# Expert fills and chunk table moved into the drain of an attention phase, first loads reordered, and a threshold's products moved within the next chunk

## The edit

The fill block, the ends of the regions and the chunk table are made by VectorE within steps 64 to 76 of the attention's loop, and SyncE issues the fills in step 66 and steps 74 to 77. The wait for the last weight stores moves from the end of the attention to the start of the experts' loads. The first loads become weights 0, rows 0 and 1, weights 1, rows 2, weights 2. GpSimd numbers the rows of a quad two steps earlier, and takes the last quad's norm in step 66 and not 68. Of the threshold's last products, two move from the end of chunks 32 and 33 to the middle of 33 and 34, and the sums of ties from the middle of 34 and 35 to the middle and the end of 35; VectorE's and ScalarE's parts move with them.

```diff
+def chunk_table(nc, dve, t, c, part):
+
+
+    tt, ts, red, stt = nc.vector.tensor_tensor, nc.vector.tensor_scalar, nc.vector.tensor_reduce, nc.vector.scalar_tensor_tensor
+    numbers = c.iota[:, 0:CHUNKS]
+    all_until = t.until[:, :].unsqueeze(1).broadcast_to([P, CHUNKS, E])
+    if part == 0:
+        tt(t.count[:, :], c.ends[:, :], c.region[:, :], ALU.subtract).then_inc(t.step, 1)
+        dve.wait_ge(t.step, 1)
+        nc.vector.tensor_copy(t.chunks_i[:, :], t.count[:, :]).then_inc(t.step, 1)
+        dve.wait_ge(t.step, 2)
+        ts(t.count[:, :], t.chunks_i[:, :], float(CHUNK - 1), None, ALU.add).then_inc(t.step, 1)
+        dve.wait_ge(t.step, 3)
+        nc.vector.tensor_copy(t.chunks_i[:, :], t.count[:, :]).then_inc(t.step, 1)
+        dve.wait_ge(t.step, 4)
+        nc.vector.tensor_single_scalar(t.chunks_i[:, :], t.chunks_i[:, :], 9, op=ALU.logical_shift_right).then_inc(t.step, 1)
+        dve.wait_ge(t.step, 5)
+        nc.vector.tensor_copy(t.blocks[:, :], t.chunks_i[:, :]).then_inc(t.step, 1)
...
+        ts(c.table[:, 0, :], t.begin[:, :], float(E * REGION), None, ALU.min).then_inc(t.step, 1)
+        ts(c.table[:, 1, :], t.expert[:, :], float(E - 1), None, ALU.min).then_inc(t.step, 1)
+        dve.wait_ge(t.step, 17)
...
+    def fills_at(s):
+
+        n = s - (TILES + 10)
+        return range(2 * n, 2 * n + 2) if 0 <= n < E // 2 else ()
...
+            if s == TILES + 2:
+                sp.wait_ge(fill_ready, 2)
+                sp.dma_start(xe_d[E * REGION:E * REGION + CHUNK, :].rearrange("(p s) w -> p s w", s=CHUNK // P), c.fill[:, :, :]).then_inc(filled, 16)
+            for e in fills_at(s):
+                sp.wait_ge(ends_ready, 2)
+                end = sp.value_load(c.ends_i[0:1, e:e + 1], min_val=0, max_val=E * REGION)
+                sp.dma_start(xe_d[bass.ds(end, CHUNK), :].rearrange("(p s) w -> p s w", s=CHUNK // P), c.fill[:, :, :]).then_inc(filled, 16)
         for par in range(2):
             sp.wait_ge(x1_stored[par], QUADS // 2 * 16)
             sp.wait_ge(ct_stored[par], QUADS // 2 * 16)
-            sp.wait_ge(w_stored[par], 3 * E // 2 * 16)
...
                     pool.wait_ge(h_ready, (g + 1) * QUAD)
-                    nc.gpsimd.iota(rows[g % RR][:, :, :, D].bitcast(I32), pattern=[[2 * P, QUAD], [1, TOPK]], base=2 * P * QUAD * g,
-                                   channel_multiplier=2).then_inc(coded, 1)
                     pool.wait_ge(dest_ready, g + 1)
                     pool.wait_ge(coded, g + 1)
                 for k in range(TOPK):
                     nc.gpsimd.indirect_dma_start(
                         xe_d, bass.IndirectOffsetOnAxis(ap=dest[g % 2][:, k, j:j + 1].bitcast(U32), axis=0),
                         rows[g % RR][:, j, k, :], None).then_inc(scattered[g % RR], 16)
-            if s % QUAD == 0:
-                g1, g2 = s // QUAD + 3, s // QUAD - 2
+            g = quad_at(s + 2, -SCAT % QUAD, SCAT // QUAD + 1)
+            if g is not None:
+                at_least(pool, scattered[g % RR], (g // RR) * 16 * TOPK * QUAD)
+                nc.gpsimd.iota(rows[g % RR][:, :, :, D].bitcast(I32), pattern=[[2 * P, QUAD], [1, TOPK]], base=2 * P * QUAD * g,
+                               channel_multiplier=2).then_inc(coded, 1)
+            if s % QUAD == 0 and s < TILES + 4 or s == TILES + 2:
+                quad = s // QUAD if s != TILES + 2 else QUADS + 1
+                g1, g2 = quad + 3, quad - 2
                 parts = [k for k, g in enumerate((g1, g2)) if 0 <= g < QUADS]
...
+            if s == TILES:
+                nc.vector.memset(c.fill[:, :, 0:D], 0.0).then_inc(fill_ready, 1)
+                nc.vector.memset(c.fill[:, :, D:].bitcast(I32), TOKENS * TOPK).then_inc(fill_ready, 1)
+            if s == TILES + 10:
+                nc.vector.tensor_copy(c.ends[:, :], spots[(QUADS - 1) % 2][:, QUAD, :]).then_inc(ends_ready, 1)
+                nc.vector.tensor_copy(c.ends_i[:, :], spots[(QUADS - 1) % 2][:, QUAD, :]).then_inc(ends_ready, 1)
+                dve.wait_ge(ends_ready, 2)
+            if TILES + 10 <= s < TILES + 13:
+                chunk_table(nc, dve, tab, c, s - TILES - 10)
...
+    made.w_stored = [(w_stored[par], 3 * E // 2 * 16) for par in range(2)]
+    made.table_ready, made.filled = (tab.step, 17), (filled, 16 * (E + 1))
...
-        sp.wait_ge(ends_ready, 1)
-        sp.wait_ge(fill_ready, 2)
-        for e in range(E):
-            end = sp.value_load(ends_i[0:1, e:e + 1], min_val=0, max_val=E * REGION)
-            sp.dma_start(xe_d[bass.ds(end, CHUNK), :].rearrange("(p s) w -> p s w", s=S), fill[:, :, :]).then_inc(filled, 16)
-        sp.dma_start(xe_d[E * REGION:E * REGION + CHUNK, :].rearrange("(p s) w -> p s w", s=S), fill[:, :, :]).then_inc(filled, 16)
-        sp.wait_ge(table_ready, 1)
-        for n in range(WR):
-            load_weights(n)
-        starts = [sp.value_load(table[0:1, 0, n:n + 1], min_val=0, max_val=E * REGION) for n in range(3)]
-        sp.wait_ge(filled, 16 * (E + 1))
+        for sem, value in before.w_stored:
+            sp.wait_ge(sem, value)
+        sp.wait_ge(*before.table_ready)
+        load_weights(0)
+        starts = [sp.value_load(c.table[0:1, 0, n:n + 1], min_val=0, max_val=E * REGION) for n in range(3)]
+        sp.wait_ge(*before.filled)
         for sem, value in before.scattered:
             sp.wait_ge(sem, value)
-        for n in range(3):
-            load_chunk(n, starts[n])
+        load_chunk(0, starts[0])
+        load_chunk(1, starts[1])
+        load_weights(1)
+        load_chunk(2, starts[2])
+        load_weights(2)
...
+        def spread_out(half):
+            act.wait_ge(sums_ready, half + 1)
+            nc.scalar.copy(spread[:, 4 * half:4 * half + 4, :], spare[0:TILES, :].rearrange("p (e q) -> p e q", e=4)).then_inc(spread_ready, 1)
...
+                    if n == FIRST_BIT + BITS + 2:
+                        spread_out(0)
             high_hidden(n, 2)
             high_hidden(n, 3)
-            if n in (FIRST_BIT + BITS + 1, FIRST_BIT + BITS + 2):
-                half = n - (FIRST_BIT + BITS + 1)
-                act.wait_ge(sums_ready, half + 1)
-                nc.scalar.copy(spread[:, 4 * half:4 * half + 4, :], spare[0:TILES, :].rearrange("p (e q) -> p e q", e=4)).then_inc(spread_ready, 1)
+            if n == FIRST_BIT + BITS + 2:
+                spread_out(1)
...
-                if n == FIRST_BIT + BITS:
-                    keep(1)
-                    keep(2)
                 if n == FIRST_BIT + BITS + 1:
-                    keep(4)
+                    keep(3)
...
                 if n == FIRST_BIT + BITS - 1:
                     keep(0)
                 if n == FIRST_BIT + BITS:
-                    keep(3)
+                    keep(1)
+                    keep(2)
+                if n == FIRST_BIT + BITS + 1:
+                    keep(4)
...
-        nc.vector.memset(fill[:, :, 0:D], 0.0).then_inc(fill_ready, 1)
-        nc.vector.memset(fill[:, :, D:].bitcast(I32), TOKENS * TOPK).then_inc(fill_ready, 1)
-        nc.vector.tensor_copy(ends_i[:, :], c.ends[:, :]).then_inc(ends_ready, 1)
         tt(z[:, :], c.m[:, 1, :], c.m[:, 0, :], ALU.subtract).then_inc(diff, 1)
-        tt(count[:, :], c.ends[:, :], c.region[:, :], ALU.subtract).then_inc(table_step, 1)
...
+        def tie_sums(half):
+            pe.wait_ge(tie_ready, 1)
+            pe.wait_ge(ranked, 12)
+            at_least(pe, spread_ready, half)
+            for e in range(4):
+                last = nc.tensor.matmul(spare[0:TILES, e * P:(e + 1) * P], tie[:, 4 * half + e, :], c.ones[:, :], start=True, stop=True)
+            last.then_inc(sums_ready, 1)
...
+            if n == FIRST_BIT + BITS:
+                pe.wait_ge(thr_spread, 1)
+                nc.tensor.transpose(spare[:, 0:P], thr_all[:, :].bitcast(F32), c.ident[:, :]).then_inc(thr_turned, 1)
             if n == FIRST_BIT + BITS + 1:
-                pe.wait_ge(tie_ready, 1)
-            if n in (FIRST_BIT + BITS + 1, FIRST_BIT + BITS + 2):
-                half = n - (FIRST_BIT + BITS + 1)
-                pe.wait_ge(ranked, 12)
-                at_least(pe, spread_ready, half)
-                for e in range(4):
-                    last = nc.tensor.matmul(spare[0:TILES, e * P:(e + 1) * P], tie[:, 4 * half + e, :], c.ones[:, :], start=True, stop=True)
-                last.then_inc(sums_ready, 1)
+                pe.wait_ge(cnt_ready, BITS + 1)
+                pe.wait_ge(ranked, 9)
+                nc.tensor.matmul(spare[:, 0:E], c.ones[:, :], cnt[:, :], start=True, stop=True).then_inc(tot_ready, 1)
+            if n == FIRST_BIT + BITS + 2:
+                tie_sums(0)
...
-        def thresholds(n):
-
-            if n == FIRST_BIT + BITS - 1:
-                pe.wait_ge(thr_spread, 1)
-                nc.tensor.transpose(spare[:, 0:P], thr_all[:, :].bitcast(F32), c.ident[:, :]).then_inc(thr_turned, 1)
-            if n == FIRST_BIT + BITS:
-                pe.wait_ge(cnt_ready, BITS + 1)
```

(55 more changed lines are left out.)

## What the kernel has to compute

```python
x = x + _L0_xattn_ref(_layernorm(x), ctx, ctx, Wq, bq, Wk, bk, Wv, bv, Wo, bo)
x = x + _L0_ffn_ref(_layernorm(x), router_weight, ff_pre_act_weight, gate_weight, ff_post_act_weight)
x = x + _L1_xattn_ref(_layernorm(x), ctx, ctx)
x = x + _L1_ffn_ref(_layernorm(x), ...)
# _L0_ffn_ref
probs = softmax(h @ router_weight.T); topk_probs, selected = top_k(probs, 2)
topk_probs = topk_probs / sum(topk_probs)
# within an expert the assignments are ordered by weight; slots from capacity (2560) on are dropped
keep = slot < capacity
pre = expert_inputs @ ff_pre_act_weight.T; gate = expert_inputs @ gate_weight.T
expert_out = (pre * silu(gate)) @ ff_post_act_weight.T
out[token] += expert_out * kept_weight
```

## Where the time went without the edit

| | |
|---|---|
| median of three runs | 1227.35 us |
| profiled execution, own time | 1229.38 us |
| its span in the trace | 1227.6 us |
| TensorE busy | 1011.1 us (82%) |
| VectorE, ScalarE, GpSimd busy | 831.6, 805.8, 690.4 us |
| TensorE busy in 400 to 420 us | 0.00 us, granted clock 0.50 |
| TensorE busy in 700 to 740 us | 40.00 us, granted clock 1.00 |
| weight load of a chunk, high and low, gate and up (1024 KB), issue to landing | 5.7 us, median of 39 |
| the same for the last product (512 KB), and for the rows (258 KB) | 3.7 us, 3.5 us |

### Profiler output for the unedited kernel

The page is one execution under the profiler, slowest core; times in us unless marked ns, Lnnn a source line. Parts: engine busy times, 40 slices in busy tenths (PEclk is TensorE's granted clock), DMA queues, the critical chain, the costliest instruction groups (busy, mean ns, idle before and its releaser), DMA issues. The chain is left out here.

```text
span 1227.6 us, 30019 instructions
## 1 busy us (share of the span) xinstructions
PE 1011.1 (82%) x9736; PEld 701.1 (57%) x9738; DVE 831.6 (68%) x2418; ACT 805.8 (66%) x1547; POOL 690.4 (56%) x1016
## 2 busy tenths in 40 slices
PE   5998989899873099999999998952999998995366
PEld 2565555565552077888888886741555555553145
DVE  4678888887874166555665565545999999994800
ACT  4797888888762066666666664633888888985032
POOL 5115656465666236666666765566566677433463
PEclk9999999999995599999999998975999999997579
DMA  5355646464537746667666664434335555322420
GB/s 148 97 160 142 187 133 198 127 187 124 149 117 238 279 156 214 206 208 228 231 205 211 226 221 163 151 90 145 93 100 156 152 143 139 86 72 90 135 76 28
DMA packets 157785, 190.69 MB, mean 155 GB/s; under 512 B 17137, under 2 KB 124308, under 8 KB 152640
## 3 DMA queue, kind: packets, MB, share of 16 engines
q1 hardware_dynamic: 146112, 168.57, 45.9%
q0 software_dynamic: 10624, 20.15, 4.9%
q10 hardware_dynamic: 896, 0.08, 0.1%
HBM read 122.32 MB, written 55.66 MB: 145 GB/s over the span
## 5 line engine op out<-in xcount | busy, mean ns | idle before, releaser
L1557 POOL DMA_INDIRECT y<-ex_ys,ex_xe x156 | 154.0, 987 | 130.0 <-ACT ex_ys L1593 92.6
L1638 DVE TENSOR_TENSOR ex_h<-ex_up,ex_sg 128x512 f32<-128x512 f32 x156 | 104.3, 687 | 152.0 <-ACT ex_sg L1606 152.0
L396 POOL DMA_INDIRECT xe<-at_rows,at_dest x128 | 126.7, 990 | 52.2 <-issue 30.2
L1606 ACT ACTIVATE ex_sg<-ex_gp 128x512 f32<-128x512 f32 x156 | 93.5, 601 | 83.7 <-PE ex_up L1912 83.7
L1582 ACT CAST ex_hh<-ex_h 128x512 fp32r<-128x512 f32 x156 | 95.6, 619 | 44.0 <-DVE ex_h L1638 44.0
L1568 POOL TENSOR_TENSOR ex_hl<-ex_h,ex_hh 128x512 fp32r<-128x512 f32 x78 | 99.5, 1309 | 35.8 <-ACT ex_hh L1582 34.5
L1190 PE MATMUL at_sc<-held_km,at_qt 64*64 64x512 f32 x512 | 93.1, 635 | 20.3 <-DVE at_pr L1058 19.1
L625 ACT ACTIVATE at_pr<-at_pr 128x1024 f32<-128x1024 f32 x64 | 68.5, 1070 | 53.4 <-DVE at_pr L520 53.3
L1200 PEld LDWEIGHTS at_pp<-held_ident,at_pr 128*128 128x128 f32 x512 | 55.6, 142 | 66.7 <-ACT at_pr L1129 66.7
L1129 ACT ACTIVATE at_pr<-at_pr 128x1024 f32<-128x1024 f32 x64 | 67.7, 1058 | 34.0 <-DVE at_pr L1058 33.9
L735 PEld LDWEIGHTS at_pp<-held_ident,at_pr 128*128 128x128 f32 x512 | 54.8, 140 | 60.4 <-ACT at_pr L625 47.7
(11 more groups left out here) (325 smaller groups left out, 2817.5 us busy)
## 6 DMA issues: line engine op xcount, KB each, us to landing
ex_wg<-w SPq DMA_DIRECT2D x39, 1024.0 KB, 5.7
ex_wo<-w SPq DMA_DIRECT2D x39, 512.0 KB, 3.7
w<-at_wout SPq DMA_DIRECT2D x24, 512.0 KB
ex_xe<-xe SPq DMA_DIRECT2D x39, 258.0 KB, 3.5
at_vd<-at_vq SPq DMA_DIRECT2D x64, 128.0 KB
at_vd<-in_ctx SPq DMA_DIRECT2D x32, 256.0 KB, 4.9
at_yq<-y SPq DMA_DIRECT2D x16, 512.0 KB, 5.5
rows<-at_rows SPq DMA_DIRECT2D x16, 512.0 KB, 3.0
```

Of the source, the lines that this page charges most:

```text
L396: nc.gpsimd.indirect_dma_start(xe_d, bass.IndirectOffsetOnAxis(ap=dest[g % 2][:, k, j:j + 1].bitcast(U32), axis=0), rows[g % RR][:, j, k, ...
L1557: nc.gpsimd.indirect_dma_start(y_d, bass.IndirectOffsetOnAxis(ap=xe[n % R][:, j, D:].bitcast(U32), axis=0), ys[n % 2][:, j, :], None, boun ...
L1606: nc.scalar.activation(sg[f % 2][:, :], gp[f % 2][:, :], ACT.Silu).then_inc(silu_done, 1)
L1638: tt(h[n % 2][:, f, :], up[f % 2][:, :], sg[f % 2][:, :], ALU.mult).then_inc(h_done, 1)
```

## On the chip

The edit saved 1.6% of the run time.

The changed kernel takes 1207.74 us (median of 4 runs, 1206.34 to 1210.80) against 1227.15 us before (4 runs); the ratio is 0.9843, with a 95% interval of 0.9820 to 0.9866, so about 19 us less. The profiled execution took 1206.97 us against 1229.38 us, its span is 1205.3 us against 1227.6 us: the two profiled executions lie 22.3 us apart, 3 us more than the medians.

The account below looks back on a forecast made before the run. TensorE was held back by late rows of chunk 0 and by waits for VectorE behind the last threshold bit, where its clock also falls. 14 + 5.5 + 1.5 = 21 us gave 1206.4 us, range 1200.5 to 1213.0.

Parts of the forecast that it names:

- first step: Start of the experts: chunk 0's rows queue behind nine fills and 4.5 MB of weights; moving these gives 14 us.
- What would end last in the drain: Attention's end: scatter lands about 406 us, last weight store about 403; first expert transpose at about 411 instead of 425.3.
- Little is given back in the drain: End of the attention: the drain has idle engines, so the moved work costs little there; no figure given.
- The threshold's waits and the clock: Behind the last threshold bit: 5.5 of 6.1 us of TensorE's waiting gone, plus 1.5 us if the clock no longer falls.
- chunks between start and threshold: Expert chunks between the two gains: TensorE runs full there, so both gains reach the end.
- The main term: Start of the experts: first expert transpose at about 411 us instead of 425.3, minus 14 us.

## Looking back

### Why the prediction was right in its sum, and where single steps missed

The prediction gave 1206.4 us; the changed kernel took 1207.7 us, a ratio of 0.9843 (0.9820 to 0.9866).

**The main cause is the order of the first loads.** The prediction's first step said that TensorE starts the experts late because the rows of chunk 0 queue behind 4.5 MB of weights and nine fills, and it took 14 us for the whole. From the exponentials of the last attention tile to the first transpose of an expert chunk the trace shows 69.5 us before and 56.0 after, 13.6 less. With nothing but the new order of loads in the old kernel that time fell to 62.1 us and the kernel by about 7 us (ratio 0.9942, interval 0.9922 to 0.9961); with the old order put back into the changed kernel it rose to 65.9 us. In the old kernel 9.1 us passed between the issue of the rows (416.2 us) and the first transpose (425.3 us), in the changed one 4.0 us (408.6 to 412.6 us). The Trainium skill, "DMA: Bandwidth & Descriptors", section "Queues, rings and completion order", says that each DMA engine consumes descriptors in ring order. By that rule rows issued behind weights are fetched behind them, and these traces agree: behind 4.5 MB of weights the rows let TensorE start after 9.1 and 8.4 us (old kernel, old order put back), behind 1.5 MB after 4.0 to 5.0 us.

**The rest of the 13.6 us is the fills and a wait in front of them.** With the new order and everything else of the change, but the fills issued behind the attention, the time was 59.9 us. So 7.4 us go with the order (69.5 to 62.1), 3.9 us with the hiding of the fills (59.9 to 56.0), and 2.2 us lie between (62.1 to 59.9). In the old kernel, and in it with the new order, SyncE waited 2.2 us for the last weight store to land before it issued the first fill; with the fills alone put back this wait was gone from that place, so the moved wait is the likely cause of the 2.2 us, argued and not shown. The chunk table delayed nothing where it was: VectorE had it ready at 401.8 us in the old kernel, while SyncE issued fills until 408.7 us. Each of these figures is a difference of two single traces; the start of the changed kernel took 56.0 us in one and 58.4 us in another kernel that has the same start, so the order is worth 7.4 to 9.9 us and the hidden fills 1.5 to 3.9 us.

**What would end last in the drain: right in part.** The prediction named the last scatter and the last weight store as the new limit, with the store held back by fills and table to about 403 us, and the first transpose at 411 us. It was the store alone: the last split on VectorE came 44.7 us behind the last exponentials and not 39.6, the first weights were issued at 405.7 us, right behind the wait for that store's landing, and the first transpose came at 412.6 us, 6.9 us later, where the prediction had about 6. So the fills' issues, 8.8 us in one piece when they stand behind the attention, gained much less than 8.8 us, since in the drain they stand between the loads and the stores of the last weight pieces on the same engine.

**"Little is given back in the drain": small, but not nothing.** Counted from the 11th tile's exponentials to the last tile's, the attention takes 278.1 us before and 280.9 us after. The four kernels whose drain is the moved one (the changed kernel, and it with the threshold's products, the load order or the fills put back) take 280.9 to 281.9 us; the old kernel with only the load order new takes 278.3 us, and with only the tiles' places new 279.2 us. So some 1 us may come with the places and the rest with the moved steps. It sits in tiles 52 to 60, where one tile's step grows from 6.54 to between 7.0 and 7.3 us and another's from 6.49 to 7.73 us. Which of the moved steps does it was not tried. Up to the last exponentials the changed kernel lost only 0.9 us all the same, since its first ten tiles were over at 75.8 us and not 77.7; that moment lay between 75.8 and 78.5 us over the seven kernels traced (the old one, the changed one and the five between them) and followed none of the edits.

**The threshold's waits and the clock: the sum right, both parts mis-sized.** The prediction took 5.5 us for the two waits of TensorE and 1.5 us for the clock that fell behind them, 7 in all. With the products alone put back into the changed kernel, the waits (2.0 and 2.9 us) and the falls of the clock returned, and the stretch of four chunks grew from 40.2 to 46.7 us, 6.4 us. Of these only 3.4 us are waiting: TensorE stood idle 4.9 us with the products put back and 1.5 us without, as new waits came up in place of the old (1.3 us before output products, 0.3 us for VectorE's hidden rows). The other 3.0 us are the clock, twice what was counted: 41.7 us of busy time against 38.7 for the same products. Between the old kernel and the changed one it was 4.6 and 2.7 us. That the two errors cancel is luck. The clock fell to 0.50 in this stretch in all four kernels with the old places of the products (two falls of 3.4 us, one of 6.8 us in the old kernel) and in none of the three with the new.

**Terms that the sum did not have.** The prediction took the chunks between start and threshold for unchanged, as TensorE is full there. It is full in both, but each f32r product follows the last by a median of 0.228 us and not 0.234, and 31 chunks take 2.9 us less. With only the tiles at their new places, and nothing moved in time, they took 2.5 us less and the kernel 0.9975 of its time (0.9960 to 0.9989). Against that stand 2.1 us more behind the experts. With only the places new it was 2.5 us more; over the five kernels with the new places that stretch took 409.2 to 411.3 us, and 408.2 and 408.5 us in the two with the old, so the places are the likely cause, from single traces. In the last chunk the clock's fall was 6.8 us long before and 3.4 us after, which goes with 1.8 us; over the seven kernels such falls of 6.8, 3.4 or no us followed none of the edits, so this part is no gain of the change.

The sum of 21 us thus stands against about 19 us between the medians and 22.3 us between the two profiled executions, which divide into 13.6 us at the start (14 foreseen), 7.2 us at the threshold (7 foreseen, 6.4 of them shown by putting the products back), 2.9 us from shorter steps and 1.8 us from the clock in the last chunk, neither foreseen, and 3.2 us lost in the two attentions and the first chunks. The main term was right in size and cause; that the rest about cancels is luck.

### What to carry to other kernels

Where a phase starts with bulk loads, issue the small transfer that starts the first engine behind only what that first work needs; here a new order of six loads gave about 7 us, and the larger move of nine fills into the drain 1.5 to 3.9 us. Work put into "idle" steps of a drain has to be read against the serial chain in the same queue: what stands between its load and its store comes back as a later end. A product at a chunk's end that waits for another engine costs its wait and, where the clock falls behind it, more: of the 6.4 us that moving two such products and their sums half a chunk later gave, 3.0 us were the clock. A forecast should price both from rows, and look for the smaller waits that come up in place of the old.

### What the runs showed of the hardware

- The step between f32r products of 512 columns with the clock at 1.00 depends on where in SBUF the tiles lie: a median of 0.234 us in the two kernels with the old places and 0.228 to 0.229 us in the five with the new ones; one pair of them has the same program otherwise. Which tile or which property of its address does it is open. The Trainium skill, "TensorE: Matmul & The Clock Gate", section "Wait — 56ns, not 53.3ns?", gives 215.7 ns from start to start at 512 columns when warm. The f32r products of these traces stay above that in either layout, at the granted clock of 1.00 too: none came under 224 ns.
- A fall of the granted clock to 0.50 costs about half its length where TensorE is busy through it: the stretch up to the last chunk's turn back took 34.6 to 34.7 us without one, 36.2 to 36.8 us with one of 3.4 us, and 38.0 us with one of 6.8 us.
- SyncE took 8.38 us to issue eight fills for each of which it first loads the address from SBUF into a register, and 0.43 us for the ninth, whose address is fixed.
- The same start of the experts, unchanged in two kernels, took 56.0 and 58.4 us from the last exponentials: a difference of under 2.5 us in that stretch between two single traces says little.
